# Setup merged into the projection stage, expert weights loaded in attention and scaled by sums of squares, first normalisation on VectorE

**Trace summary.** The page is one execution under the profiler, slowest core; times in us unless marked ns, Lnnn a source line. Parts: engine busy times, 40 slices in busy tenths (PEclk is TensorE's granted clock), DMA queues, the critical chain, the costliest instruction groups (busy, mean ns, idle before and its releaser), DMA issues. The chain is left out here.

```text
span 924.5 us, 26895 instructions
## 1 busy us (share of the span) xinstructions
PE 712.6 (77%) x9768; PEld 620.3 (67%) x9769; DVE 635.3 (69%) x1645; ACT 460.5 (50%) x720; POOL 357.7 (39%) x324
## 2 busy tenths in 40 slices
PE   1287773999999994433399999999999999999920
PEld 1154442888888883331288989898989898989910
DVE  5479985799999996779656656565656565453547
ACT  0577751988888882642144444443444444333300
POOL 0122202788888884410223333332323333332200
PEclk9999995999999995555599999999999999999965
DMA  9768883434343430225477111111111111111059
GB/s 302 243 209 293 287 287 111 94 88 93 90 90 92 91 71 12 103 69 182 142 245 259 47 45 46 40 49 34 49 40 43 45 41 45 40 51 34 25 183 362
DMA packets 124576, 108.00 MB, mean 117 GB/s; under 512 B 57741, under 2 KB 112015, under 8 KB 124528
## 3 DMA queue, kind: packets, MB, share of 16 engines
q1 hardware_dynamic: 117712, 89.68, 31.1%
q0 software_dynamic: 6816, 17.71, 6.1%
HBM read 77.73 MB, written 30.54 MB: 117 GB/s over the span
## 5 line engine op out<-in xcount | busy, mean ns | idle before, releaser
L1462 ACT ACTIVATE phase_region<-bank,zero,s_pre 128x512 f32<-128x512 f32 x142 | 110.4, 778 | 225.0 <-PE bank L1396 225.0
L1396 PE MATMUL bank<-phase_region,expert_weights 128*128 128x128 f16 x3408 | 205.3, 220 | 2.1 <-ACT phase_region L1454 2.1
L1418 PE MATMUL bank<-expert_weights,phase_region 128*128 x1704 | 205.6, 279 | 0.2
L1396 PEld LDWEIGHTS bank<-phase_region,expert_weights 128*128 x3408 | 199.1, 98 | 4.5 <-issue 2.5
L1418 PEld LDWEIGHTS bank<-expert_weights,phase_region 128*128 128x128 f16 x1704 | 167.4, 100 | 23.3 <-issue 1.3
L1348 POOL DMA_INDIRECT expert_out<-beside_region,attn_weights x71 | 72.0, 1014 | 269.9 <-DVE beside_region L1473 258.4
L715 POOL TENSOR_TENSOR phase_region<-phase_region 128x1024 f16<-128x1024 f32 x64 | 136.4, 2132 | 27.7 <-ACT phase_region L834 19.2
L1487 DVE TENSOR_SCALAR phase_region<-phase_region,s_hid 128x512 f16<-128x512 f32 x142 | 69.0, 486 | 90.6 <-ACT phase_region L1462 90.2
L1489 DVE SCALAR_TENSOR_TENSOR phase_region<-phase_region,s_hid 128x512 f16<-128x512 f32 x142 | 106.7, 751 | 5.1
L1339 POOL DMA_INDIRECT beside_region<-x_split,attn_weights x71 | 70.8, 997 | 69.2 <-issue 66.5
L757 DVE TENSOR_REDUCE bank<-bank 128x8 f32<-128x512 f32 x128 | 85.0, 667 | 18.0 <-ACT beside_region L828 13.7
(11 more groups left out here) (181 smaller groups left out, 1030.1 us busy)
## 6 DMA issues: line engine op xcount, KB each, us to landing
expert_weights<-in_L_ffn_w_dram SPq DMA_DIRECT2D x32, 1024.0 KB, 6.2
qk_split<-beside_region SPq DMA_DIRECT2D x64, 128.0 KB
phase_region<-qk_split SPq DMA_DIRECT2D x64, 128.0 KB, 2.4
expert_weights<-expert_out SPq DMA_DIRECT2D x8, 1024.0 KB, 13.3
v_split<-beside_region SPq DMA_DIRECT2D x8, 544.0 KB, 4.5
beside_region<-v_split SPq DMA_DIRECT2D x64, 68.0 KB, 2.3
expert_weights<-in_ctx_dram SPq DMA_DIRECT2D x4, 1024.0 KB, 10.5
residual<-in_x_dram SPq DMA_DIRECT2D x4, 1024.0 KB, 11.9
```

What stands on the lines that cost most here:

```text
L1396: last = nc.tensor.matmul(psb[tile.par * NQ + q][:, (f % SQ) * SLOTS:(f % SQ + 1) * SLOTS], w1_tile(e, a, c, f), xT[:, tile.par, 2 * s + c ...
L1418: last = nc.tensor.matmul(psb[4 + tile.par][:, 0:E], hid[:, tile.par, s, f, :], w2_tile(e, a, f), start=(n == 0), stop=(n == len(OUTPUT_TE ...
L1462: nc.scalar.activation(gel[:, q], psb[tile.par * NQ + q][:, :], ACT.Gelu, bias=zero1[:, :], scale=s_pre[:, :]).then_inc(gel_done, 1)
```

**Starting point.**

| what | us |
|---|---|
| time, median of 3 runs | 927.75 (926.48 to 928.71) |
| profiled execution: own time / span | 926.19 / 924.5 |
| busy: PE, PEld, DVE, ACT, POOL | 712.6, 620.3, 635.3, 460.5, 357.7 |
| 0 to 25 (setup): PE, DVE, ACT busy | 3.65, 13.90, 2.48 |
| 25 to 150 (projections): PE, DVE, ACT busy; DMA share | 85.77, 95.44, 79.75; 0.73 |
| 165 to 340 (attention): MB moved by DMA | 16.10 |
| 411 to 450 (routing): PE, DVE, ACT busy | 10.27, 37.20, 6.50 |
| mean granted clock of the execution | 0.896 |

**Computes.**

```python
def reference(x, ctx, Wq, Wk, Wv, Wo, gate_w, w1, w2):
    x = x + xattn(layernorm(x), ctx, ctx, Wq, Wk, Wv, Wo)   # per 64x64 block: softmax(q k^T * scale) v, summed
    x = x + ffn(layernorm(x), gate_w, w1, w2)
    return x

def ffn(x, gate_w, w1, w2):
    probs = softmax(x @ gate_w)
    topw, topi = top_k(probs, 2);  topw = topw / topw.sum(-1)
    return sum over experts i of combine[..., i] * (gelu(x @ w1[i]) @ w2[i])
```

**Patch.** The setup's block is gone. Its work is at the head of the projection block: the weight scales are made as soon as the five weight matrices are in, group 0's statistics run before them, and the context's maximum is taken in between and after, with its own all-reduce and scale. The first quarter of x is loaded ahead of the context. The 16 loads of expert weights (1 MB each) are issued in the attention stage, one every fourth unit, and their bound is no maximum but the sum of squares of each partition, taken by ScalarE in the routing stage; reloads in rank order wait for those sums. The first normalisation is one subtract-and-multiply on VectorE for each batch row, in place of an activation on ScalarE with a bias.

```diff
         with nc.Block() as block:
             @block.sync
             def _(sp):
-                def weight(w, m, gr): ...          # one expert's matrix in each group
+                for n, w in enumerate((wq, wk, wv, wo)):
+                    sp.dma_start(wst[:, n], ...).then_inc(weights_in, 16)
+                sp.dma_start(gst, ...).then_inc(gate_in, 16)
+                load_x(0)
+                for q in range(4):
+                    sp.dma_start(ctx_all[...], ...).then_inc(ctx_in[q], 16)
+                for q in range(1, 4):
+                    load_x(q)
 ...
                 def factors(gr):
                     nc.vector.reciprocal(rstd[:, gr.par, :], sd[:, gr.par, :]).then_inc(rstd_done, 1)
                     dve.wait_ge(rstd_done, gr.g + 1)
-                    nc.vector.scalar_tensor_tensor(nmr[:, gr.par, :], mv[:, gr.par, :, 0], -1.0, rstd[:, gr.par, :],
-                                                   ALU.mult, ALU.mult).then_inc(nmr_done, 1)
+                    if gr.o >= 1:
+                        dve.wait_ge(xh_split, gr.g)
+                    for b in range(G4):
+                        last = nc.vector.tensor_scalar(xh[:, b, :], gr.row(b), mv[:, gr.par, b, 0:1],
+                                                       rstd[:, gr.par, b:b + 1], ALU.subtract, ALU.mult)
+                    last.then_inc(xh_done, 1)
                 def body(gr):
-                        largest(gr, 0)
 ...
-                        largest(gr, 1)
 ...
+                dve.wait_ge(weights_in, 64)
+                nc.vector.tensor_reduce(absmax[:, 0:4], wst..., ALU.max, apply_absolute_value=True).then_inc(w_absmax, 1)
+                dve.wait_ge(gate_in, 16)
+                nc.vector.tensor_reduce(absmax[:, WG:WG + 1], gst, ...).then_inc(w_absmax, 1)
                 statistics(Group(0, 0))
+                dve.wait_ge(w_gmax, 1)
+                link = pow2_scales(dve, 0, 5, wchain, None)
 ...
                 factors(Group(0, 0))
+                ctx_largest(0)
+                nc.vector.tensor_scalar(gT[:, 0], gst, ...)
+                for n in range(4):
+                    dve.wait_ge(weights_hi, n + 1)
+                    nc.vector.scalar_tensor_tensor(WT[:, 1, n]..., psb[4 + n][:, :], ...)
+                for q in range(1, 4):
+                    ctx_largest(q)
+                nc.vector.tensor_reduce(absmax[:, CTX:CTX + 1], cmax, AX.X, ALU.max).then_inc(ctx_absmax, 1)
+                dve.wait_ge(ctx_gmax, 1)
+                link = pow2_scales(dve, CTX, CTX + 1, cchain, None)
 ...
                 groups(dve, body)
-                dve.wait_ge(amx_done, 2 * NG)      # the expert weights' scales
 ...
             @block.scalar
             def _(act):
                 def body(gr):
-                        for b in range(G4):
-                            last = nc.scalar.activation(xh[:, b, :], nx.row(b), ACT.Identity,
-                                                        bias=nmr[:, nx.par, b:b + 1], scale=rstd[:, nx.par, b:b + 1])
 ...
+                        parts = (ctx_hi, x_copy) if nx.o >= 1 else (x_copy, ctx_hi)
+                        for part in parts:
+                            part(gr, nx)
 ...
             # attention
+                def weight(un):
+                    expert, m = un.i + un.o // TU, un.o // 4 % 2
+                    sp.dma_start(WSF[...], (w1, w2)[m][bass.ds(expert, 1)]...).then_inc(w_ld, 16)
                 def body(un):
                         stacks(nxt)
+                    if un.exists() and un.o % 4 == 0:
+                        weight(un)
 ...
             # routing
         def load_rank(sp, rank):
-            if rank >= 1:
+            if rank == 0:
+                sp.wait_ge(squared, 2)
+            else:
+                sp.wait_ge(squared, 2 * NX)
                 sp.wait_ge(w_in, rank * 32)
 ...
+                dve.wait_ge(squared, 2 * NX)       # behind the 32 steps that build the lists
+                nc.vector.tensor_reduce(absmax[:, W1:W2 + 1], norms..., AX.X, ALU.max).then_inc(w_norm, 1)
+                dve.wait_ge(e_gmax, 1)
+                link(...)                          # two operations on the bits: a power of two near the root
+                wlink = pow2_scales(dve, W1, W2 + 1, echain, None)
+                ...
+                for k in range(2):
+                    nc.vector.tensor_scalar(coef[:, :, k], ew[:, k, :], s_out[:, :], None, ALU.mult)
 ...
                 nc.scalar.activation(ew[:, 1, :], ew[:, 0, :], ACT.Exp, ...).then_inc(exped, 1)
+                act.wait_ge(w_ld, 2 * NX * 16)
+                for e in range(NX - 1, -1, -1):
+                    for m in range(2):
+                        w = WSF[:, (2 * e + m) * CH:(2 * e + m + 1) * CH]
+                        nc.scalar.activation(w, w, ACT.Square, accum_out=norms[...]).then_inc(squared, 1)
+                act.wait_ge(scaled, 1)
                 for k in range(CHUNKS):
                     weights_hi(act, 0, k)
```

More of the change, by code:

```diff
@@ L193, in pow2_scales @@
             return link
[L196 to L199, removed]
+        wst = WSF[:, 0:4 * EC * E].rearrange("p (w c n) -> p w c n", w=4, c=EC)
+        gst = WSF[:, 4 * EC * E:4 * EC * E + EC * NX].rearrange("p (c n) -> p c n", c=EC)
+        cmax = WSF[:, 5 * EC * E:5 * EC * E + 4]
         ctx_all = WSF[:, (NPIECE + 1) * PIECE - B * E:(NPIECE + 1) * PIECE]
-        (weights_in, gate_in, ctx_in0, ctx_in1, ctx_in2, ctx_in3, x_in0, x_in1, x_in2, x_in3, absmax_done, gmax_done, chain, scales_done, ident_set, ident_done, cmax_done,
-         weights_T, weights_hi, weights_split, consts_done, gate_hi) = sems(
+        (weights_in, gate_in, ctx_in0, ctx_in1, ctx_in2, ctx_in3, x_in0, x_in1, x_in2, x_in3, w_absmax, w_gmax, wchain,
+         w_scaled, ctx_absmax, ctx_gmax, cchain, ctx_scaled, ident_set, ident_done, eps_set, cmax_done, weights_T,
+         weights_hi, weights_split, gate_hi) = sems(
@@ L204, in build @@
             "weights_in", "gate_in", "ctx_in0", "ctx_in1", "ctx_in2", "ctx_in3", "x_in0", "x_in1", "x_in2", "x_in3",
-            "absmax_done", "gmax_done", "chain", "scales_done",
-            "ident_set", "ident_done", "cmax_done", "weights_T", "weights_hi", "weights_split", "consts_done", "gate_hi")
+            "w_absmax", "w_gmax", "wchain", "w_scaled", "ctx_absmax", "ctx_gmax", "cchain", "ctx_scaled", "ident_set",
+            "ident_done", "eps_set", "cmax_done", "weights_T", "weights_hi", "weights_split", "gate_hi")
@@ L208, in build @@
         ctx_in, x_in = [ctx_in0, ctx_in1, ctx_in2, ctx_in3], [x_in0, x_in1, x_in2, x_in3]
         QB = B // 4
[L210 to L296, removed]
@@ L309, in build @@
         vS = beside(G4 * 2 * H * VW, F16).rearrange("p (b s h v) -> p b s h v", b=G4, s=2, h=H)
[L310 to L313, removed]
+        (mv_done, sd_done, rstd_done, xh_done, xh_hi, xh_split, x_T, c_T, x_split, c_hi, c_split,
          q_mm, k_mm, v_mm, q_hi, k_hi, v_hi, q_split, k_split, v_split, st_q, st_k, st_v, ones_set, bn_done,
-         c_copied, w_ld0, w_ld1, amx_done, w_absmax, w_gmax, wchain) = sems(
-            "mv_done", "sd_done", "rstd_done", "nmr_done", "xh_done", "xh_hi", "xh_split", "x_T", "c_T", "x_split",
+         c_copied) = sems(
+            "mv_done", "sd_done", "rstd_done", "xh_done", "xh_hi", "xh_split", "x_T", "c_T", "x_split",
             "c_hi", "c_split", "q_mm", "k_mm", "v_mm", "q_hi", "k_hi", "v_hi", "q_split", "k_split", "v_split",
-            "st_q", "st_k", "st_v", "ones_set", "bn_done", "c_copied", "w_ld0", "w_ld1", "amx_done",
-            "w_absmax", "w_gmax", "wchain")
-        w_ld = [w_ld0, w_ld1]
+            "st_q", "st_k", "st_v", "ones_set", "bn_done", "c_copied")
         class Group:
@@ L354, in _, with load_x @@
             def _(sp):
[L355 to L368 removed]
+                def load_x(q):
+                    sp.dma_start(xres[:, q * QB:(q + 1) * QB],
+                                 x[q * QB:(q + 1) * QB].rearrange("b s e -> s b e")).then_inc(x_in[q], 16)
+                for n, w in enumerate((wq, wk, wv, wo)):
+                    sp.dma_start(wst[:, n], w.rearrange("(c p) n -> p c n", p=P)).then_inc(weights_in, 16)
+                sp.dma_start(gst, gate_w.rearrange("(c p) n -> p c n", p=P)).then_inc(gate_in, 16)
+                load_x(0)
+                for q in range(4):
+                    sp.dma_start(ctx_all[:, q * QB * E:(q + 1) * QB * E].rearrange("p (b e) -> p b e", e=E),
+                                 ctxt[q * QB:(q + 1) * QB].rearrange("b s e -> s b e")).then_inc(ctx_in[q], 16)
+                for q in range(1, 4):
+                    load_x(q)
+                def body(gr):
+                    g = gr.g
                     if gr.exists():
@@ L387, in _ @@
             def _(dve):
+                for r in range(S // BLK):
+                    for c in range(S // BLK):
+                        nc.vector.memset(wcoef[r * BLK:(r + 1) * BLK, c:c + 1], float(counts[r, c]) / 8.0)
```

(118 more changed lines are left out.)

56 lines of the change are left out of this document (26 added, 30 removed).

**Forecast.** The prediction named no single bound; it priced three touched stages: start and projections with their loop (-13 -2 -4), attention (+1) and routing (+5), about -13 us in all, giving 914.5 us, range 907 to 922.

**Outcome.** About level: a run takes 0.31% less time than it did.

The changed kernel takes 925.60 us (median of 19 runs, 920.62 to 930.63) against 929.05 us for the kernel before in the same series (925.86 to 931.04). The ratio is 0.9969, 95% interval 0.9957 to 0.9981: about 3 us faster, where 13 us had been forecast and 907 to 922 us given as the range. The profiled execution took 927.16 us with a span of 925.4 us, so that it is one of the slower ones; read its stages, not its total.

A forecast was written before the change was run, and what follows sets the result against it.

The forecast's parts named there:

- Attention, forecast +1 us: Attention stage, now taking 16 MB of expert weights: 1 us allowed for the added loads.
- operands are asked for about three units ahead: Attention: operand loads are requested about three units before use; given beside the 1 us allowed.
- a forecast 0.7: Attention: the weight loads raise the DMA share from 0.4 to about 0.7.
- The strongest way to be slower: Weight loads delay operand loads on the same queue: 1 us at each of 16, squares 2.5 us, about 938; slower 0.07.
- The start, forecast -13 us: Start and projections: group 0's work runs while the context still arrives, only the context scale waiting; 13 us off.
- about the 9 that had been forecast: Start: key projection from about 31 us, value projection near 40.
- The loop, forecast -2 us and -4 us at its end: Projection loop: VectorE loses reductions, gains normalisation, 2 us off; 4 us off at the end from ScalarE's store wait.
- the chain through both projections and their evictions: Loop: value and key projections with two evictions each run in sequence, about 12 us of a 12.3 to 12.7 us period.
- Routing, forecast +5 us: Routing: reduction, all-reduce and scales join the chain, about 3 us, then the first chunks' conversion; plus 5 us.
- the 29 to 34 forecast: Routing: 16 squares on ScalarE after the exponential take 29 to 34 us, ending at 442 to 446.
- The sum: Whole kernel: -13 -2 -4 +1 +5, about -13 us, giving 914.5 us.

**Why the prediction was wrong: a saving was given back to the DMA queue.**

The main cause of the outcome is that the 16 MB of expert weights moved into attention cost about 11 us there, where 1 us had been allowed. Attention took 213.0 us in place of 203.0 before the change, and PE waited 10.9 us in it for operand loads, where the kernel before never waited. With the 16 loads left out of the changed kernel (and the squares taken of other data of the same size), attention took 202.1 us, the waits were gone, and the time fell from 925.6 to 913.57 us. That is as large as the gap between the 3 us that the change brought and the 13 us that were forecast. That 913.57 us also lies close to the forecast time is partly luck. In that kernel's trace the start and the loop gave 13.6 us where 19 had been forecast, attention 0.9 us where nothing had been, and routing cost 3.0 where 5 had been forecast; the expert tiles and the combination took 3.0 us less than before the change, which nobody had forecast and for which no cause is shown.

Point by point:

- **Attention, forecast +1 us: wrong, it was +10.** The step that failed was that operands are asked for about three units ahead, so that 1 us would cover slower loads. Three units are 9.5 us. Measured in time, the last query and key load of a unit is issued 5.9 us before its use (median, kernel before), and with the weight loads beside them such loads took up to 7.0 us to land, where the longest had been 3.7. The median time from issue to landing rose from 2.4 to 3.3 us for queries and keys and from 2.3 to 4.6 us for values. The rise of the DMA share, from 0.4 to a forecast 0.7, was itself too low: it became 0.83. The strongest way to be slower that had been named, a stall at each of the 16 loads, was the right mechanism, at 10.9 us in all in place of 16, and it should have been in the sum: from 195 us to 308 us PE's waits come about every 12 us, as the 1 MB loads do. Whether the size of a load or the total of the traffic is what counts stays open. With each 1 MB load cut in four and spread over the units, the longest wait fell from 3.4 to 1.0 us and the longest landing of a query and key load from 7.0 to 4.5 us, yet PE waited 10.9 us again and attention took 211.4. In that kernel SyncE, with more issues to make, waited for PE only 1.4 us in place of 27.2, and issued the query and key loads 3.2 us before their use in place of 6.4: late issues had come in place of late landings. Nothing was run that moves the operand loads earlier.
- **The start, forecast -13 us: it was -4.9.** The mechanism, work of group 0 while the context still arrives, was right, and its size was not. Two things were missed. First, GpSimd goes from its select to its all-reduce to a subtraction, to the all-reduce and back to a subtraction in the first 45 us. Before the first four of these five it stood idle for 5.8 to 8.3 us with nothing shown to wait for, so that the weight scales were made at 19.9 us; with the maxima taken on PE these stretches vanished, the scales came at 14.9 us and the first value projection moved from 48.2 to 45.0 us; the time was 921.8 us, 3.8 less. Without the loads in attention the same edit moved the time by only 1.2 us. By the Trainium skill, GPSIMD Engine Reference, section 2.1, Instruction dispatch, the first call to freshly loaded code costs about 6 us more and shows as no instruction. The trace agrees that no instruction is shown, but has 8.2 and 8.3 us; that these stretches are the loading of code is inferred. Secondly, with the maxima on PE the context maxima still end at 31 us, not 28, and the key projection follows 5.1 us later, where 3 had been forecast; from there to the value projection it takes 8.5 to 8.8 us, about the 9 that had been forecast. These 5 us are read from the rows and were not tried. The clock is not among the reasons. The granted clock of 25 to 50 us was 1.00 before the change and 0.70 after it, but it was 0.94 in the changed kernel without the loads in attention, whose first value projection starts at 48.4 us against 48.2. The value projection waits for evictions of the query and key projections, and on ScalarE these stand behind the high part of the next group's normalised rows: in the changed kernel they begin at 44.5 us, 2 us after the key projection has ended.
- **The loop, forecast -2 us and -4 us at its end: it was -4.1 and -3.9.** From the first value projection to the seventh it took 71.3 us in place of 75.4, a period of 11.8 us where it was 12.3 to 12.7; the last period was 2.5 us shorter, and from there to the first score product it took 1.4 us less. The mechanism held, and the loop gave twice its forecast. VectorE had become free, yet the period stayed at the 12 us or so that had been forecast for the chain through both projections and their evictions, and ScalarE's wait of 4.19 us for a store is gone.
- **Routing, forecast +5 us: it was +3.5.** The squares take 1.89 us each, 30.4 us together, within the 29 to 34 forecast, and end before VectorE's lists, so that only the reduction, the all-reduce and the scales come on top, 2.4 us, and a gather that lands later.
- **The sum.** Start, loop and its end gave 12.9 us at the first score product, against 19 forecast, because the start fell 8 us short and the loop with its end gave 2 more; attention took back 10 and routing 3.5. The profiled execution was 1 us longer than the one before the change, the medians 3 us shorter: the changed kernel scatters over 10 us, the kernel before over 5.

The other place for the loads is worse. Moved back into the projections, two at once in every group, they freed attention (202.6 us) but made ScalarE wait 22.3 us for the stores of queries and keys; the projections took 15 us longer and the kernel 934.1 us. In the kernel before the two of a group had been issued about 3 us apart, with VectorE's maxima between. That this spacing is what had kept the stores quick was not tried.

**What to carry to other kernels.**

A transfer that is moved off a stage has to be paid in the stage where it lands: price it by the landing times of the loads already there and by how early those are asked for, not by the idle share of the DMA. How early is read from the trace, from issue to use in microseconds; turns of a loop say too much. Cutting a transfer into smaller ones costs issues, and these can make the issuing engine late. Before a serial setup is dissolved into its neighbour, look at which engine changes its kind of work more often in the new order; four idle stretches of 5.8 to 8.3 us on an engine that is 39% busy are seen only in the idle column. The run that leaves the moved work out altogether, all else equal, gives its price at once; the one that puts it back where it was priced a different schedule.

**What the runs showed of the hardware that was not expected.**

- GpSimd stood idle for 5.8 to 8.8 us when an all-reduce followed its select or tensor operations, or they followed it, and once for 10.5 us, in the kernel with the loads put back. A copy between them starts at once (18.50 us, right behind the all-reduce). Where GpSimd is idle anyway the stretch is hidden: the all-reduce in routing came 0.1 us after its input was ready, 41 us after the last operation.
- In the changed kernel even the first select waits 8.2 us, at 9.41 us, and 7.5 to 9.0 us in the three other kernels that keep the all-reduces. In the kernel before and in the three with all maxima on PE it ran by 1.7 us. Before the change, tensor operations follow the last all-reduce of an execution; after it none do. That one execution leaves to the next what GpSimd has loaded would explain this, and is inferred from these eight traces, not tried.
- A VectorE operation on a small tile took far longer beside a GpSimd operation: the scaling of the gate weights, 128x16, took 0.23 us at 24.22 us in the changed kernel, and 1.52 us where it ran beside GpSimd's subtraction of 18.63 to 20.75 us:

```profile
18.63 2.12 POOL L437 TENSOR_TENSOR phase_region<-phase_region 128x1024 f16<-128x1024 f32 x1 [3.77 <-ACT phase_region L475]
19.26 1.52 DVE L393 TENSOR_SCALAR gate_weights<-expert_weights,to_fp_scale 128x16 f16<-128x16 f32 x1
```

  It ended with GpSimd's operation, to 0.03 us. The Trainium skill, SBUF — State Buffer, section Who interferes with whom, calls the port pair that the two share an exclusive lock, which one of them holds for a whole instruction while some kinds of VectorE operation are blocked; the end time agrees with that.
- The share of the DMA engines is not bytes alone: the same 16 MB of weights beside the same operand loads took 82.6% as 1 MB transfers and 66.2% as quarters, at 170 and 172 GB/s.
